# Both opening layer norms and quantisations placed in the prologue of a macaron transformer block

**Profiler page.** One profiled execution on the slowest core, in us unless ns is written; L12 is line 12 of the kernel. 1 busy time (PEld: TensorE's weight loads), 2 busy tenths in 40 slices (PEclk: granted clock), 3 DMA queues, 4 the chain that ended last, 5 costly groups with the idle time before them and its releaser, 6 DMA issues. The chain is left out here.

```text
span 2206.6 us, 41814 instructions
## 1 busy us (share of the span) xinstructions
PE 1941.3 (88%) x12746; PEld 1193.9 (54%) x12746; DVE 2016.1 (91%) x3961; ACT 1731.2 (78%) x4473; POOL 845.0 (38%) x759
## 2 busy tenths in 40 slices
PE   2578999999999999999999999989999999999865
PEld 2244555555555555555555555555555555555543
DVE  6567999999999999999999999999999999999865
ACT  2468878888888888888888888878888887888751
POOL 3223434334443443344334444443443343434321
PEclk9889999999999999999999999999999999999987
DMA  2134545554554565446555654555555555555432
GB/s 69 36 65 78 109 90 114 113 97 96 110 111 91 110 113 109 97 94 111 106 95 108 114 109 98 100 106 92 111 113 107 102 92 109 106 97 100 97 63 61
DMA packets 741632, 215.21 MB, mean 98 GB/s; under 512 B 706464, under 2 KB 741152, under 8 KB 741408
## 3 DMA queue, kind: packets, MB, share of 16 engines
q1 hardware_dynamic: 741408, 212.54, 50.3%
HBM read 19.53 MB, written 16.78 MB: 16 GB/s over the span
## 5 line engine op out<-in xcount | busy, mean ns | idle before, releaser
L1226 PE MATMUL gu_ps<-wgu_hi,xT 128*128 128x512 f16 (+1 forms) x3072 | 925.4, 366 | 119.8 <-DMA xT<-f_dq 105.0
L569 POOL TENSOR_TENSOR tile_area<-tile_area,h_rs 128x704 f32<-128x704 f32 x256 | 393.2, 1536 | 1090.2 <-DVE h_rs L1070 1090.1
L1226 PE MATMUL gu_ps<-wgu_lo,xT 128*128 128x512 f16 (+1 forms) x1536 | 562.7, 366 | 0.0
L1226 PEld LDWEIGHTS gu_ps<-wgu_hi,xT 128*128 128x128 f16 x3072 | 303.6, 99 | 457.3 <-DMA xT<-f_dq 105.5
L1292 PE MATMUL out_ps<-wd_hi,hT 128*128 128x256 f16 x1536 | 357.4, 277 | 45.2 <-DMA hT<-h_dq 43.6
L1292 PE MATMUL out_ps<-wd_lo,hT 128*128 128x256 f16 x1536 | 357.3, 277 | 0.0
L838 ACT ACTIVATE tile_area<-gu_ps,gu_unit 128x704 f32<-128x704 f32 x256 | 214.9, 839 | 137.2 <-PE gu_ps L1226 135.6
L1118 DVE SCALAR_TENSOR_TENSOR tile_area<-gu_ps,gu_unit,tile_area 128x704 f32<-128x704 f32 x256 | 236.1, 922 | 61.0 <-PE gu_ps L1226 55.6
L1022 DVE SCALAR_TENSOR_TENSOR tile_area<-h_y,tile_area 128x704 f32<-128x704 bf16 x256 | 235.3, 919 | 27.2 <-ACT h_y L748 26.8
L748 ACT ACTIVATE h_y<-tile_area 128x704 bf16<-128x704 f32 x256 | 199.8, 781 | 69.3 <-POOL tile_area L569 69.3
L1226 PEld LDWEIGHTS gu_ps<-wgu_lo,xT 128*128 128x128 f16 x1536 | 151.8, 99 | 144.7 <-issue 6.8
(11 more groups left out here) (170 smaller groups left out, 3949.6 us busy)
## 6 DMA issues: line engine op xcount, KB each, us to landing
x<-in_L_attn_x SPq DMA_DIRECT2D x32, 512.0 KB, 4.2
out<-x_later SPq DMA_DIRECT2D x32, 512.0 KB, 3.7
hT<-h_dq SPq DMA_TRANSPOSE x256, 3.6
pT<-p SPq DMA_TRANSPOSE x128, 3.3
xT<-f_dq SPq DMA_TRANSPOSE x64, 4.3
w_raw<-in_L_ffn_w_down SPq DMA_DIRECT2D x1, 704.0 KB, 7.4
w_raw<-in_L_ffn_w_gate SPq DMA_DIRECT2D x1, 640.0 KB, 4.5
w_raw<-in_L_ffn_w_up SPq DMA_DIRECT2D x1, 640.0 KB, 5.6
```

What stands on the lines that cost most here:

```text
L569: g.tensor_tensor(blocks(h_xq[:, n % 2, :], FB), blocks(hid[:, n % 2, :], FB), per_block(h_rs[:, n % 2, 0:FB], FB), ALU.mult).then_inc(xq_ ...
L1226: ins = t_.matmul(dst, x, y, start=(i == 0), stop=(i == len(todo) - 1))
```

**Old kernel.**

| what | before |
|---|---|
| median time (3 runs, 2209.01 to 2218.82) | 2210.73 us |
| profiled execution, its own time | 2208.55 us |
| its span | 2206.6 us |
| PE busy | 1941.3 us (88%) |
| DVE busy | 2016.1 us (91%) |
| ACT busy | 1731.2 us (78%) |
| POOL busy | 845.0 us (38%) |

**Task.**

```python
def fp4_quant_dequant(x):                       # blocks of 16 along the last dim
    scale = jnp.maximum(jnp.max(jnp.abs(xb), axis=-1, keepdims=True) / 6.0, 1e-12)
    idx = jnp.searchsorted(_MID, jnp.abs(xb / scale))
    return _GRID[idx] * jnp.sign(xb) * scale
def ffn(x):
    h = silu(fp4_linear(x, w_gate)) * fp4_linear(x, w_up)
    return fp4_linear(h, w_down)                # I = 704
x = x + 0.5 * ffn(layernorm(x))
x = x + attention(layernorm(x))                 # softmax(q k) + eye - mean, times x
x = x + 0.5 * ffn(layernorm(x))
```

**Modification.** A sequence's front is started earlier for the first two sequences only: sequence 0 at slot (-1, 0) in place of (-1, 4), and sequence 1 at (-1, 4) in place of (0, 4). The load of sequence 1's input is started with the first of these. The early list grows from five slots to nine, and the tables that place them between the weight units (POOL, DVE) and the transposing turns (ACT, PE) are new. A number on the left of a table is the unit or turn after which the slots on the right are emitted; 5 and 6 in DVE's table are the points after the last unit and after the last low half. No operation is added or taken away.

```diff
+            if (it, j) == (-1, 0):
+                start(s, "front")
+                info["front"].append((1, 0))
+            if (it, j) == (-1, TILES):
+                start(s, "front")
+                info["front"].append((1, 1))
-            if j == TILES and 0 <= it + 1 < SEQS:
+            if j == TILES and 2 <= it + 1 < SEQS:
                 start(s, "front")
                 info["front"].append((1, it + 1))
             if j == 6 and 0 <= it < SEQS:
                 start(s, "afront")
-            if j == 0 and 1 <= it + 1 < SEQS:
+            if (it, j) == (-1, 0) or j == 0 and 2 <= it + 1 < SEQS:
                 start(s, "load")
...
-        POOL_EARLY = {1: (0,), 2: (1,), 3: (2, 3), 4: (4,)}
-        DVE_EARLY = {1: (0,), 6: (1, 2, 3, 4)}
-        ACT_EARLY = {-1: (0,), 3: (1,), 6: (2,), 7: (3, 4)}
-        PE_EARLY = {7: (0, 1), 10: (2,), 13: (3,), 14: (4,)}
+        POOL_EARLY = {0: (0,), 3: (1, 2, 3, 4), 4: (5, 6, 7, 8)}
+        DVE_EARLY = {0: (0,), 5: (1,), 6: (2, 3, 4, 5, 6, 7, 8)}
+        ACT_EARLY = {-1: (0, 1), 1: (2,), 2: (3,), 5: (4,), 7: (5,), 11: (6, 7, 8)}
+        PE_EARLY = {7: (0,), 8: (1,), 14: (2, 3, 4, 5), 15: (6, 7, 8)}
...
-        early = [s for s in slots if (-1, TILES) <= (s.it, s.j) <= (0, 0)]
+        early = [s for s in slots if (-1, 0) <= (s.it, s.j) <= (0, 0)]
         rest = slots[slots.index(early[-1]) + 1:]
```

**Outcome.** The kernel needs nearly the same time, 0.41% less.

| what | before | after |
|---|---|---|
| median time (14 runs of each) | 2211.18 us | 2202.90 us |
| lowest to highest | 2205.64 to 2220.82 us | 2195.12 to 2208.38 us |
| profiled execution, its own time | 2208.55 us | 2197.25 us |
| its span | 2206.6 us | 2194.8 us |
| PE / DVE / ACT / POOL busy | 1941.3 / 2016.1 / 1731.2 / 845.0 us | 1937.6 / 2015.5 / 1730.4 / 844.6 us |

The ratio after to before is 0.9959, 95% interval 0.9945 to 0.9972, about 9 us by the ratio and 8.3 us by the medians. The busy time of every engine is the same within 4 us: what went is waiting.

The account below looks back on a forecast made before the run. The prediction took the ramp, where the change acts, to be bound by chains of waits, with no engine full. Its terms summed as 2 + 4 = 6 us of 2210.7, giving 2205 us, range 2196 to 2213.

Parts of the forecast that it names:

- First term: Start, sequence 0's normalisation ahead of the down turns: first gate/up matmul 6 us earlier, first hidden product about 2 us earlier.
- Second term: Sequence 1's first tile: silu 5.7 us sooner with its front done early, but query projection awaits transposed tokens; 4 us counted.
- The other side: Ahead of the first tile: second front's 13.8 us paid in full, some 9 us back later; 5 us lost, 2216 us.

**Why the total came out as predicted, and which step was wrong.**

**The main cause.** The gain comes from the earlier place of sequence 0's front (its layer norm and quantisation) in the prologue. With that part alone moved the kernel took 2204.57 us beside 2212.41 before, ratio 0.9959 (0.9941 to 0.9976), the same as for the whole change (0.9959, interval 0.9945 to 0.9972). With the early run of sequence 1's front alone it took 2210.08 us, ratio 0.9995 (0.9978 to 1.0012), no difference that the runs can see.

What each part gave can also be followed in the traces by the lead of an instruction, which is its start before less its start in the other kernel. At the 24th silu, some 290 us into the kernel, the lead is 6.1 us for the first part alone, 1.8 for the second alone and 8.7 for both. The second part thus adds some 2 us at most. From 8.7 less 6.1 come 2.6 us, of which 0.5 is a later start of the weights' work in the execution with the first part alone. From the other side, 1.7 of the 1.8 us come from sequence 0's last down matmuls, which ran at a granted clock of 1.00 in that execution, as against 0.54 before and 0.57 with both parts moved. The timed runs don't separate so little.

**How it comes about.** Before, the normalisation of sequence 0 stood on ScalarE behind all sixteen turns that transpose the weights and started at 60.96. Now it starts at 53.43, the lift (ScalarE's next step of the front) follows the first four of the eight turns for the down weights, and the rounding on VectorE runs beside the second front's sums and squares on ScalarE. The first gate/up matmul runs at 69.30 in place of 76.81.

**The second front ahead of the first tile costs about 3 us.** The prediction had this mechanism right: sequence 1's front stands ahead of the first silu and hidden product on ScalarE and VectorE, and TensorE's lead of 7.5 us is a lead of 4.3 us at the first hidden product. With sequence 1's front alone moved, that product came 3.9 us later than before, with 0.7 of it already at the first matmul.

**First term, mis-sized.** The prediction said that the first matmul would come 6 us sooner and the first hidden product 2. It was 7.5 and 4.3.

Of the matmul's gain the prediction took some 2 us off, since the lift would follow four turns and the squares would delay two more. That loss did not come: from the normalisation to the first matmul there are 15.87 us after and 15.85 before. The four turns lay where ScalarE had waited for GpSimd before, 4.11 us ahead of the lift; now the scaled tokens were there at 59.59 and the lift began at 59.62.

The hidden product hangs on the end of the second front: it starts at 77.84, right behind the front's last product on VectorE (77.24 to 77.92). The prediction priced this front at the 13.8 us that it took from normalisation to last product before; in the prologue it took 66.71 to 77.92, 11.2 us. With 13.8 the hidden product would have led by 1.7 us, close to the 2 that were predicted, so the front's length is the step that failed. VectorE shows where the 2.6 us went. Before, the front's next step on VectorE stood behind the residual addition of sequence 0's last tile, which waited for TensorE's down matmuls:

```profile
111.15 1.06 ACT L787 ACTIVATE f_y<-f_xq 128x1024 bf16<-128x1024 f32 x1 [3.83 <-POOL f_xq L631]
...
114.41 0.48 DVE L1134 SCALAR_TENSOR_TENSOR x_later<-out_ps,h_sigma,x 128x256 f32<-128x256 f32 x1 [5.01 <-PE out_ps L1292]
114.81 1.22 DVE L1139 SCALAR_TENSOR_TENSOR f_t<-f_y,f_xq 128x1024 f32<-128x1024 bf16 x1
```

After, no tile's work lies between them:

```profile
72.89 1.06 ACT L793 ACTIVATE f_y<-f_xq 128x1024 bf16<-128x1024 f32 x1 [4.11 <-POOL f_xq L637]
...
73.98 1.22 DVE L1145 SCALAR_TENSOR_TENSOR f_t<-f_y,f_xq 128x1024 f32<-128x1024 bf16 x1 [3.13 <-ACT f_y L793]
```

From the lift to VectorE's step it was 3.66 us before and 1.09 after; from the normalisation to the lift it was 6.2 both times.

**Second term, right size, wrong reason.** The prediction counted 5.7 us won at the fifth silu (sequence 1's first), where TensorE had waited 8.75 us for sequence 1's transposed front, and took about 2 of them back, because the query projection, the attention's first matmuls, would wait for the transposed tokens of the attention front. From the first hidden product to the projection the lead grew by 4.5 us, against 4 predicted: 6.7 won up to the fifth silu and 2.2 lost behind it. But no wait for those tokens stands ahead of the projection. TensorE had nothing to do for 5.0 us until ScalarE, done with the attention front, ran the fifth silu; then the sixth tile's matmuls went at a granted clock of 0.61, part of them at 1.2 GHz, and took 5.75 us where before they took 3.9 at 1.00. With that wait filled with products that nobody reads they took 3.74 us at full clock, and the projection came 2.2 us sooner, 2.0 of it from these matmuls; only then did it wait for the tokens, 0.53 us. That the loss came near the predicted size was luck. The Trainium skill, page "TensorE: Matmul & The Clock Gate", section "HAM oscillation — how this bites in real kernels", tells of a kernel in which the wait for data between two bursts of matmuls lets the clock drop, so that the next burst starts at the lower one. The traces agree, with 0.58 before, behind 8.75 us of idle TensorE, and 0.61 after, behind 5.00.

**Why the sum fitted.** 2 + 4 was predicted and 4.3 + 4.5 measured in the traces; the medians differ by 8.3 us. The time, 2202.9, lies 2.1 us under the 2205 that was forecast, and inside the range of 2196 to 2213. It was the first term that was too small.

**The other side.** The prediction's worst case had the second front paid in full ahead of the first tile with the first matmul still at its old place, at 2216 us. That was made, near enough, by moving sequence 1's front alone: it took 2210.08 us beside 2212.41 before. The front's cost ahead of the first tile was 3 us, not 14, since most of it overlaps the transpose and the first tile's matmuls, and 3.8 us came back where TensorE's wait for sequence 1's transpose had been.

**What to carry to other kernels.**

In a ramp that no engine fills, follow one instruction through both traces and write down its lead at several places: a lead that is won, spent and won again shows where each part of a change acts, which neither the span nor a total of waits does. Before a lead is put down to the change, compare the granted clock of the matmuls on the way: in one kernel 1.7 us of lead came from a group that ran at 1.00 in that execution and at 0.54 in the other. Before a wait is counted as gain, ask what stands behind it on the same engine and what now ends last: here a wait of 8.75 us gave back under 4 (the lead went from 5.1 us ahead of it to 8.8 behind it), because a shorter one took its place and the half-clock matmuls moved from one tile to the next. Before a chain of work is priced by its old length, ask what it waited for there: 2.6 of the second front's 13.8 us were a wait for another tile's matmuls. When a change moves two things, time each alone: here one of the two had the whole gain that timing can see.

**What was not expected of the hardware.**

The same later instructions, in the same order, drifted against each other by several us between executions. The lead of the kernel with both fronts early went from 8.7 us at 297 us to between 9.9 and 12.8 behind 373 us, that of the kernel with sequence 1's front alone from 1.8 to between -6.0 and 1.0. A gain of a few us is thus read from the flat part of the lead close to the change, and from many timed runs, and not from the span of one profile: the two spans here differ by 11.8 us, the medians by 8.3.

Nor did the same matmuls get the same clock in every trace. Sequence 0's last 17 down matmuls, each time behind a wait for a transpose, ran at a granted clock of 0.54 before (idle for 3.12 us just ahead), 0.57 with both fronts early (3.22 us), 0.50 with sequence 0's front alone (1.25 us), 1.00 with sequence 1's alone (1.68 us) and 1.00 in the changed kernel whose later wait of 5.0 us was filled (1.72 us).
